# Second-layer values and result projected across with weights stationary, 512 columns a matmul, then transposed back

## The edit

In the second layer `values` becomes `values_across`: the two weights are stationary and the 512 tokens stream, in two matmuls, to a feature-by-token result. ScalarE copies it to vT and adds the bias, which now lies along partitions. `turn_values` transposes it back into the same bank in four pieces, and VectorE copies it to vbd without adding the bias. `output` becomes `output_across`, a ScalarE copy to zT, and `turn_output`. The places in TensorE's order of a step change with it. The last chunk's result keeps the old form.

```diff
--- before.py
+++ after.py
@@ -139,7 +139,8 @@
         for k, p in enumerate("qk"):
             xvs[p] = xn[k][:].rearrange("e p f -> e (p f)")
         attT, xo, osb = fT, z, ctx_sb
-        vb_bc = sb("vb_bc", [128, D])
+        vb_c = sb("vb_c", [128, 1])
+        vT = sb("vT", [128, TOK])
         ob_bc = sb("ob_bc", [128, D])
         qb_c = sb("qb_c", [128, 1])
         qbs_c = sb("qbs_c", [128, 1])
@@ -193,6 +194,7 @@
         q_ps, q_hi, q_r, q_mid, q_lo = sem("q_ps"), sem("q_hi"), sem("q_r"), sem("q_mid"), sem("q_lo")
         k_ps, k_hi, k_r, k_mid, k_lo = sem("k_ps"), sem("k_hi"), sem("k_r"), sem("k_mid"), sem("k_lo")
         v_ps, v_ok = sem("v_ps"), sem("v_ok")
+        vT_ps, vT_ok, oT_ps, oT_ok = sem("vT_ps"), sem("vT_ok"), sem("oT_ps"), sem("oT_ok")
         sc_ps, max_ok = sem("sc_ps"), sem("max_ok")
         m_hi, m_r, m_mid, m_parts = sem("m_hi"), sem("m_r"), sem("m_mid"), sem("m_parts")
         mT_pe, mT_ok = sem("mT_pe"), sem("mT_ok")
@@ -517,7 +519,7 @@
             def vectors():
 
                 nc.scalar.dma_start(gw1_nat[:], gw1).then_inc(d_vec, 16)
-                nc.scalar.dma_start(vb_bc[:], vb[None, :].broadcast_to([128, D])).then_inc(d_vec, 16)
+                nc.scalar.dma_start(vb_c[:], vb[:, None]).then_inc(d_vec, 16)
                 nc.scalar.dma_start(ob_bc[:], ob[None, :].broadcast_to([128, D])).then_inc(d_vec, 16)
                 nc.scalar.dma_start(gb1_c[:], gb1[:, None]).then_inc(d_vec, 16)
                 nc.scalar.dma_start(gw2T[0:GH, :], gw2.rearrange("e g -> g e"), allow_slow_non_contiguous=True).then_inc(d_vec, 16)
@@ -602,6 +604,23 @@
                         vbd[c.k][S * b:S * b + S, :, :, VW * b:VW * b + DH].rearrange("t p h d -> t (p h) d"),
                         pa[0][S * b:S * b + S, :].rearrange("t (p d) -> t p d", d=DH), ACT.Relu)
                 last.then_inc(v_ok, 1)
+
+            def values_across(c):
+
+                act.wait_ge(vT_ps, c.c + 1)
+                if after(c.c):
+                    act.wait_ge(v_ps, c.n)
+                nc.scalar.activation(vT[:], pa[0][:], ACT.Identity, bias=vb_c[:]).then_inc(vT_ok, 1)
+
+            def output_across(c):
+
+                act.wait_ge(oT_ps, c.c + 1)
+                if after(c.c - 1):
+                    act.wait_ge(o_ps, c.c - 1)
+                else:
+                    act.wait_ge(d_z[c.k], NC // 2 * 16)
+                    act.wait_ge(pool_ok, NC)
+                nc.scalar.copy(zT[c.k][:], pa[1][:]).then_inc(oT_ok, 1)
 
             def maxT(c):
                 act.wait_ge(mT_pe, c.n + 1)
@@ -692,6 +711,10 @@
                 exps(a, 6, 7)
                 if of(d, 0):
                     z_turned(d)
+                if of(v, 1):
+                    values_across(v)
+                if of(d, 1):
+                    output_across(d)
                 products(a, 1)
                 if of(v, 0):
                     values(v)
@@ -811,10 +834,9 @@
                 if after((c.n - 1) * 8):
                     dve.wait_ge(av_ps, (c.n - 1) * 8)
                 for b in range(2):
-                    last = nc.vector.tensor_tensor(
-                        vbd[c.k][S * b:S * b + S, :, :, VW * b:VW * b + DH],
-                        pa[0][S * b:S * b + S, :].rearrange("t (p h d) -> t p h d", p=NP, h=H),
-                        vb_bc[S * b:S * b + S, :].rearrange("t (o h d) -> t o h d", o=1, h=H).broadcast_to([S, NP, H, DH]), ALU.add)
+                    last = nc.vector.tensor_copy(
+                        vbd[c.k][S * b:S * b + S, :, :, VW * b:VW * b + DH].rearrange("t p h d -> t (p h) d"),
+                        pa[0][S * b:S * b + S, :].rearrange("t (p d) -> t p d", d=DH))
                 last.then_inc(v_ok, 1)
 
             def result(c):
@@ -1047,19 +1069,36 @@
                     last = nc.tensor.matmul(pa[1][:, cols], xvs["o"][:, cols], W("oU"), start=False, stop=True)
                 last.then_inc(o_ps, 1)
 
+            def output_across(c):
+
+                pe.wait_ge(xv_ok["o"], c.c + 1)
+                nc.tensor.matmul(pa[1][:], W("oW"), attT[:], start=True, stop=False)
+                nc.tensor.matmul(pa[1][:], W("oU"), xvs["o"][:], start=False, stop=True).then_inc(oT_ps, 1)
+
+            def turn_output(c):
+                pe.wait_ge(oT_ok, c.c + 1)
+                for p in range(NP):
+                    last = nc.tensor.transpose(pa[1][:, 128 * p:128 * p + 128], zT[c.k][:, 128 * p:128 * p + 128], ident[:])
+                last.then_inc(o_ps, 1)
+
             def values(c, prep):
 
-                if c.layer == 0:
-                    pe.wait_ge(q_r if prep.layer == 0 else k_r, prep.n + 1)
-                else:
-                    pe.wait_ge(xv_ok["v"], c.c + 1)
+                pe.wait_ge(q_r if prep.layer == 0 else k_r, prep.n + 1)
                 for p in range(NP):
                     cols = slice(128 * p, 128 * p + 128)
-                    if c.layer == 0:
-                        last = nc.tensor.matmul(pa[0][:, cols], cT[c.r][:, cols], W("wv"), start=True, stop=True)
-                    else:
-                        nc.tensor.matmul(pa[0][:, cols], cT[c.r][:, cols], W("vW"), start=True, stop=False)
-                        last = nc.tensor.matmul(pa[0][:, cols], xvs["v"][:, cols], W("vU"), start=False, stop=True)
+                    last = nc.tensor.matmul(pa[0][:, cols], cT[c.r][:, cols], W("wv"), start=True, stop=True)
+                last.then_inc(v_ps, 1)
+
+            def values_across(c):
+
+                pe.wait_ge(xv_ok["v"], c.c + 1)
+                nc.tensor.matmul(pa[0][:], W("vW"), cT[c.r][:], start=True, stop=False)
+                nc.tensor.matmul(pa[0][:], W("vU"), xvs["v"][:], start=False, stop=True).then_inc(vT_ps, 1)
+
+            def turn_values(c):
+                pe.wait_ge(vT_ok, c.c + 1)
+                for p in range(NP):
+                    last = nc.tensor.transpose(pa[0][:, 128 * p:128 * p + 128], vT[:, 128 * p:128 * p + 128], ident[:])
                 last.then_inc(v_ps, 1)
 
             def scores(c, unit):
@@ -1221,19 +1260,23 @@
                     scores(m, 3)
                 if s.gate is not None:
                     gate_logits(s.gate, a)
+                if of(v, 1):
+                    values_across(v)
                 times_values(a, 4)
                 times_values(a, 5)
-                if of(v, 1):
-                    values(v, p)
                 if of(d, 0):
                     turn_z(d, p)
+                if of(d, 1):
+                    output_across(d)
                 times_values(a, 6)
                 times_values(a, 7)
+                if of(v, 1):
+                    turn_values(v)
                 if m is not None:
                     scores(m, 4)
                     scores(m, 5)
                 if of(d, 1):
-                    output(d)
+                    turn_output(d)
                 if s.gate is not None:
                     pe.wait_ge(g_dve, 1 + 15 * s.gate)
                 turn(a, 1)
```

## The program it belongs to

```python
x = x + xattn(layernorm(x), ctx, ctx, Wq, Wk, Wv)     # first layer, relu projections
h = layernorm(x)                                      # second layer, on z
# per batch item: two of eight low-rank experts, chosen and weighted by a gate
def svd_moe(x, Wm, U, S, V, b):                       # x: 128 batch x 64 tokens x 128
    return x @ Wm.T + sum_k gate_k * ((x @ V_k.T) * S_k) @ U_k.T + b
q, k, v = svd_moe(h, q..) * SCALE, svd_moe(h, k..), svd_moe(h, v..)
ctx = softmax(q k^T) v                                # 16 heads of 8
x = x + svd_moe(ctx, o..)
```

## Where the time went without the edit

| what | value |
|---|---|
| time, median of 3 runs | 679.67 us (677.07 to 679.97) |
| the profiled execution, its own time | 677.03 us |
| span of its profile | 675.3 us |
| busy in the span: PE, DVE, ACT, POOL | 607.4, 471.1, 328.2, 216.1 us |
| one second-layer step, 480.24 to 502.43 | 22.19 us |
| busy in that step: PE, DVE, ACT, POOL | 21.90, 15.17, 7.55, 4.72 us |
| TensorE clock granted in that step | 1.00 |
| chain that ended last, share of the span | PE 65%, DMA 13%, DVE 4%, ACT 4% |

### Its profile

One profiled execution on the slowest core, in us unless ns is written; L12 is line 12 of the kernel. 1 busy time (PEld: TensorE's weight loads), 2 busy tenths in 40 slices (PEclk: granted clock), 3 DMA queues, 4 the chain that ended last, 5 costly groups with the idle time before them and its releaser, 6 DMA issues.

```text
span 675.3 us, 23585 instructions
## 1 busy us (share of the span) xinstructions
PE 607.4 (90%) x9754; PEld 440.4 (65%) x9754; DVE 471.1 (70%) x1254; ACT 328.2 (49%) x655; POOL 216.1 (32%) x324
## 2 busy tenths in 40 slices
PE   3634979899898989899999999999999999999995
PEld 1423767677676767666666776667667766776784
DVE  3473768788787868776787686767676767675752
ACT  3611658787787867464444233323342234323360
POOL 4570345445354534333332022202220222112010
PEclk9965979999898989899999999999999999999997
DMA  7997598999989897877768684577567846785311
GB/s 160 246 275 150 142 233 217 263 242 251 265 220 260 222 260 181 227 205 206 196 165 211 174 205 144 145 175 184 160 151 174 206 138 153 173 206 145 70 37 32
DMA packets 193764, 126.06 MB, mean 187 GB/s; under 512 B 24014, under 2 KB 181358, under 8 KB 193646
## 3 DMA queue, kind: packets, MB, share of 16 engines
q1 hardware_dynamic: 192568, 124.17, 72.1%
q10 hardware_dynamic: 1090, 0.39, 0.5%
HBM read 64.05 MB, written 58.72 MB: 182 GB/s over the span
## 4 chain that ended last, share of the span: by engine, by line
PE 65%; DMA 13%; SPq 5%; DVE 4%; issue 4%; ACT 4%; POOL 2%; ACTq 1%; DVEq 1%; POOLq 0%
PE ps_s L1078 15%; PE ps_av L1112 8%; DMA qst<-q_parts_dram 7%; PE ps_s L1098 6%; PE ps_a L1017 5%; PE ps_a L1018 4%; DMA q_parts_dram<-qpart 4%; PE ps_a L1046 3%; SPq L343 3%; PE ps_a L1061 3%; PE ps_a L1013 3%; PE ps_a L1040 2%; PE ps_a L1007 2%; PE ps_a L1047 2%; PE ps_a L1025 2%
## 5 line engine op out<-in xcount | busy, mean ns | idle before, releaser
L625 ACT ACTIVATE prob<-ps_s 128x512 f32<-128x512 f32 x256 | 144.2, 598 | 116.3 <-PE ps_s L1098 115.0
L772 DVE TENSOR_REDUCE mx<-ps_s 128x8 f32<-128x512 f32 x256 | 164.7, 686 | 37.9 <-PE ps_s L1078 35.9
L1078 PE MATMUL ps_s<-kbd,qst 96*64 96x128 bf16 x2048 | 142.2, 293 | 30.7 <-DMA qst<-q_parts_dram 15.1
L1078 PEld LDWEIGHTS ps_s<-kbd,qst 96*64 96x64 bf16 x2048 | 104.9, 125 | 72.2 <-issue 35.4
L1098 PEld LDWEIGHTS ps_s<-qst,kbd 102*128 102x128 bf16 x2048 | 85.9, 118 | 41.2 <-issue 36.8
L1098 PE MATMUL ps_s<-qst,kbd 102*128 102x64 bf16 x2048 | 91.7, 199 | 8.6 <-DMA qst<-mxT 8.1
L438 POOL CAST qpart<-q_rest 128x512 bf16<-128x512 f32 x32 | 19.5, 610 | 226.0 <-DVE q_rest L750 226.0
L1112 PEld LDWEIGHTS ps_av<-prob,vbd 128*18 128x18 f32 x4096 | 60.3, 98 | 34.8 <-issue 19.9
L1112 PE MATMUL ps_av<-prob,vbd 128*18 128x64 f32 x4096 | 82.0, 221 | 0.1
L802 DVE TENSOR_TENSOR att<-ps_av,rden 64x128 f32<-64x128 f32 x256 | 73.8, 288 | 4.8
L632 ACT COPY av_sb<-ps_av 128x512 f32<-128x512 f32 x64 | 37.6, 587 | 63.2 <-PE ps_av L1112 62.8
(11 more groups left out here) (126 smaller groups left out, 930.0 us busy)
## 6 DMA issues: line engine op xcount, KB each, us to landing
kbd<-k_parts_dram SPq DMA_DIRECT2D x64, 384.0 KB, 6.2
qst<-q_parts_dram SPq DMA_DIRECT2D x32, 768.0 KB, 7.2
q_parts_dram<-qpart SPq DMA_DIRECT2D x32, 512.0 KB, 3.2
k_parts_dram<-kpart SPq DMA_DIRECT2D x32, 384.0 KB, 3.4
k_parts_dram<-kpart SPq DMA_DIRECT2D x32, 256.0 KB, 3.5
q_parts_dram<-qpart SPq DMA_DIRECT2D x32, 256.0 KB, 4.2
x<-in_x_dram SPq DMA_DIRECT2D x16, 256.0 KB, 6.7
ctx_sb<-in_ctx_dram SPq DMA_DIRECT2D x16, 256.0 KB, 6.9
```

What stands on the lines that cost most here:

```text
L625: nc.scalar.activation(prob[n % 4].rearrange("p h t -> p (h t)"), s2[n % 2][:], ACT.Exp).then_inc(exp_ok, 1)
L772: nc.vector.tensor_reduce(mx[:, 2 * g:2 * g + 2, :].rearrange("q b (g p) -> q g b p", p=NP)[:, :, :, p], s1[unit % 2][:].rearrange("q (g b ...
L1078: last = nc.tensor.matmul(s1[unit % 2][S * a:S * a + S, 128 * j:128 * j + 128], qst[c.r][0:ROWS, h, p, :], kbd[c.r][0:ROWS, h, :, p], star ...
```

## Timing with the edit

The edit cost 4.5% of the run time.

The changed kernel takes 707.93 us (median of 4 runs, 706.55 to 709.01), against 679.77 us before it: 1.0446 of the time, 95% interval 1.0398 to 1.0494. It is slower by 28 us, and 18 were predicted. The profiled execution took 707.11 us, with a span of 705.3.

The account below looks back on a forecast made before the run. TensorE was taken to bound the second layer (21.90 of 22.19 us a step). 679.7 + 12 of net work + 8 of stall = 699.7, put at 698 us since idle time may absorb some stall; range 689 to 705.

Parts of the forecast that it names:

- both terms: Second layer: net extra TensorE work of about 12 us, and a TensorE stall on VectorE of 8 us.
- TensorE sets the time in the second layer, ScalarE has room.: Second layer: TensorE matmuls fill 21.90 of a 22.19 us step; ScalarE, with 7.5 us of work, can take two copies.
- The wide matmuls save about 0.06 us each.: Second-layer projections: written across 1.92 us against 1.98 us, saving about 0.06 us each, perhaps 0.15 after other work.
- The turns cost 0.44 us, net 0.4 a projection, 12 us.: TensorE, second layer: four transposes a projection add 0.44 us, net 0.4, for 16 values and 15 results: about 12 us.
- Query ranks then wait 0.7 us in 11 steps for the result to be read, 8 us, where before there were 0.23 us to spare.: TensorE before the next step's query ranks: VectorE's 3.4 us queue against about 2.5 us of work, 8 us stall.
- The wait comes because VectorE now gets the values only after the last attention products.: VectorE, second layer: values arrive just before the scores for the maxima, so its 3.4 us queue starts late; stall 0.7 us.

## Looking back

### Why the prediction was wrong: the direction held, both terms were too small, and one had the wrong cause

The main cause of the measured outcome (707.93 us against 679.77): the change takes the result's matmuls, 1.9 us, out of the place where they covered VectorE, and it gives TensorE, which had no room, eight transposes more a step for a shape of matmul that saves next to nothing. A steady step of the second layer went from 22.19 to 24.23 us. Of the 2.04 us, 1.00 is the lost cover: it went when VectorE was made to take the result before the last maxima (step 23.23 us, the kernel at 1.031 of before in place of 1.045). The other 1.04 is work. With three of every four transposes left out on top, the step fell to 22.70. The prediction had 18 us in all, 698 us.

The steps of the prediction, one by one.

- "TensorE sets the time in the second layer, ScalarE has room." Right. ScalarE went from 7.55 to 8.82 us of work in a step, and in the steady steps its two copies hold up nothing. In the first three steps with values across they do: the copy of vT stands behind that of z, and TensorE waits 0.69 us each time, 2 us in all that the sum did not have.
- "The wide matmuls save about 0.06 us each." Right in size. With the shape alone changed, a step, which has two such projections, was 22.07 us, 0.12 shorter. The Trainium skill, page "Perfetto Trace Analysis", section "Matmuls", says that larger matmuls are more efficient than smaller ones when possible. These traces agree with the sign; the gain is 0.14 of 3.87 us, since the narrow products already ran at 0.22 us each with their weight loads under them.
- "The turns cost 0.44 us, net 0.4 a projection, 12 us." Too small. They take 0.58 us (values) and 0.50 (result) up to the start of the next work, where the 0.44 was read off a turn that followed like work; each stands next to matmuls of another kind, which may be the reason but was not tested by itself. Wide values and result took 1.92 and 1.91 us in the changed kernel against 1.98 and 1.89 before, so little came back. 0.52 us for each of 16 values and 15 results is 16 us.
- "Query ranks then wait 0.7 us in 11 steps for the result to be read, 8 us, where before there were 0.23 us to spare." The wait, its place and its 11 steps were right; it is 0.90 us in the profile, and taking it away gave back 1.00, 11 us. Three sizes were off. The plain copy to vbd takes 689 ns as the addition did, not 0.1 to 0.2 us less. The two hand-overs between the engines were left out: 0.11 us from the turned values to VectorE's copy, 0.15 from the result's end to the query ranks. And behind the turned values TensorE had 2.67 us of work (501.89 to 504.56), not 2.5, which gives a little back. The 0.23 us to spare did not exist: they are the hand-over of 0.15 us, and 0.08 us by which the chain's start of the ranks (492.38) differs from the timeline's (492.30). The query ranks of the kernel before already start at the first moment that the result allows, and the result as soon as its own matmuls are done. Nothing elsewhere absorbed any of the wait.
- "The wait comes because VectorE now gets the values only after the last attention products." Wrong, and the step that failed in its reasoning. VectorE never started them earlier: the trace of before already shows its addition into vbd released by the attention products (L1112), which still read the buffer it fills. With the values alone across, just as late, the step was 22.59 us and the profile has no wait of the query ranks. With the result alone across, and the values in their old form, the wait was 1.14 us. With nothing but the old result matmuls moved ahead of the last attention products, no turn and no copy, it was 1.57 us and the step 23.82. That kernel took 1.045 of before, as much as the whole change, but some 6 us of it are a lower TensorE clock that the changed kernel's steps do not have. From the end of the last attention products VectorE's queue needs 3.8 us until its result frees the bank; TensorE had 4.0 us of work there. The change left it 3.25, with the turned values in it, and made VectorE's answer 4.15 us, as it now starts behind that turn: 0.90 us of wait. The late values thus lengthen the one side by 0.36 us and the other by 0.58; on balance they shorten the wait, from the 1.14 us of the result alone to 0.90.

Put together: 16 us of work, 11 us of lost cover and 2 us for ScalarE's order in the first steps make 29. A term that no step of the prediction had comes on top: behind the last query ranks TensorE waits 0.96 and 0.95 us for the maxima (the matmuls that turn them), which it does not do in that place of the kernel before, 2 us. That makes 31. In the two profiled executions the second layer, from its first query ranks to the end, took 394.0 us before and 427.1 in the changed kernel, 33 longer; the part ahead of it was 3.0 us shorter in the changed kernel, and 275 to 281 us long in all eight profiles. So the 28 us of the medians are met only roughly.

What is not settled: of the 33 us, some 2 near the end, where the work of the last chunks thins out, were not traced to a cause. No version was tried that keeps the result matmuls in place while turning the values early, and none that takes the result first in the kernel before, where the query ranks stand at the same edge.

### What to carry to other kernels

Before moving work in a saturated engine's order, ask what it hides where it stands: count, from the event that releases the other engine's queue to the next instruction that needs that queue's output, the work on both sides, here 4.0 against 3.8 us, the hand-overs between the engines included. A matmul form that needs a turn back is not paid for by longer matmuls where the short ones already hide their weight loads; price the form by itself and price the turn next to unlike work. Where the trace names a releaser other than the data an instruction reads, look for the second wait in the code: here it was the buffer being written that set the start.

### What the runs showed of the hardware that was not expected

An idle wait of TensorE can be followed by a lower clock. With only the result matmuls moved ahead of the last attention products, TensorE was idle for 1.57 us ahead of the query ranks in each of 11 steps, and the granted clock fell in four of them: at 453.08 it was 0.54 for the next 3 us, that is mostly the lower of its two levels (1.2 GHz against 2.4), after 7 us of unbroken work and the wait, and the pair of wide matmuls took 1.91 us in place of 1.10. Such a step was 1.2 us longer than its neighbours. In the other seven steps the same wait left it at 1.00, and so did waits of 0.90 us (the changed kernel) and 1.14 us (the result alone across) in 11 steps each. A wait a little longer was followed by a fall once: with the values alone across, behind a wait of 1.27 us at 411.58, the clock was 0.57 from 413 to 417 us, and that step was 2.0 us longer than its counterpart before, the others 0.4; in the kernel before the same wait, 1.26 us, left it at 1.00. So these runs show no length of wait that decides it. The Trainium skill, page "TensorE: Matmul & The Clock Gate", section "What's actually happening", has the array's clock gated by how busy it has been lately, at half or full rate; these rows agree with the two levels and with a fall behind idle time.

The copy of 64x512 f32 from PSUM on VectorE is no faster than the addition of a broadcast operand: 689 ns either way.

From the end of VectorE's reading of a bank to the start of the TensorE matmul that overwrites it there were 0.15 us in every steady step looked at, in all eight kernels profiled, whether the profile listed a wait of TensorE or not.
